# Attention and a mixture of experts on eight cores: expert rows transposed by DMA, one-hot buffers moved, weight casts in thirds

### What is the reference?

```python
def layer(x):                                   # x: (4, 4096, 1024) f32
    x = x + attn(layernorm(x))                  # 16 heads of 64, causal, K and V from a rank-128 latent
    return x + ffn(layernorm(x))

def ffn(hidden_states):
    x = hidden_states.reshape(-1, 1024)
    shared_out = silu(x @ shared_gate_w.T) * (x @ shared_up_w.T) @ shared_down_w.T   # 1024 wide
    p = softmax(x @ router_weight.T)            # 32 experts
    _, top_idx = top_k(p + e_score_bias, 6)
    top_w = take_along_axis(p, top_idx, -1)
    top_w = top_w / clip(top_w.sum(-1, keepdims=True), 1e-12)
    combine = zeros((T, 32)).at[arange(T)[:, None], top_idx].add(top_w)
    gate, up = split(einsum('th,eih->tei', x, gate_up_proj), 2, axis=-1)             # 512 each
    y = einsum('tei,ehi->teh', silu(gate) * up, down_proj)
    return einsum('teh,te->th', y, combine) + shared_out
```

### Which lines change?

Rows of a block are transposed by one DMA on SP's queue, issued two blocks ahead of use, into four buffers where there were two; TensorE's transposes, VectorE's copy and their semaphores go. The buffers behind it in SBUF move up. The one-hot buffers move to a region that holds nothing else at that time, and VectorE's wait for the stores of the normed rows comes after the one-hots instead of before. Each expert's cast is three DMAs instead of two, of 1 MB of bf16 each, with at most two in flight (before: two experts, that is four DMAs); and experts 24 to 26 are issued before GpSimd waits for the end of the output projection.

```diff
--- before.py
+++ after.py
@@ -140,8 +140,8 @@
     tB = at("tB", 79872, 512, F32)
     tC = at("tC", 81920, 512, F32)
     tD = at("tD", 83968, 512, F32)
-    ohr = at("ohr", 65536, 2 * 768, BF16)
-    ohb = at("ohb", 68608, 2 * 1536, BF16)
+    ohr = at("ohr", 158464, 2 * 768, BF16)
+    ohb = at("ohb", 161536, 2 * 1536, BF16)
     tCmp = at("tCmp", 65536, 1024, F32)
     slotf = at("slotf", 69632, 512, F32)
     fbt = at("fbt", 74752, 128, F32)
@@ -167,10 +167,10 @@
     wbytes = at("wbytes", 0, NSLOT * 2 * WROW, mybir.dt.uint8)
     wsl = wbytes[:, :].bitcast(BF16)
     xg = at("xg", 172032, 4096, BF16)
-    xT = at("xT", 180224, 2048, BF16)
-    hmb = at("hmb", 184320, 1024, BF16)
-    hTb = at("hTb", 186368, 1024, BF16)
-    ysb = at("ysb", 188416, 2048, F32)
+    xT = at("xT", 180224, 4096, BF16)
+    hmb = at("hmb", 188416, 1024, BF16)
+    hTb = at("hTb", 190464, 1024, BF16)
+    ysb = at("ysb", 192512, 2048, F32)
     cb = at("cb", 0, 4 * 7168, F32)
 
     C0 = 200704
@@ -238,7 +238,8 @@
     gath_g = [sem(f"gathg{s}") for s in range(NSLOT)]
     gath_d = [sem(f"gathd{s}") for s in range(NSLOT)]
     xg_in = [sem(f"xg_in{s}") for s in range(4)]
-    b_tp, b_xT, b_gate, b_up = sem("b_tp"), sem("b_xT"), sem("b_gate"), sem("b_up")
+    xt_in = [sem(f"xt_in{s}") for s in range(4)]
+    b_gate, b_up = sem("b_gate"), sem("b_up")
     b_silu, b_mul, b_ht, b_hT = sem("b_silu"), sem("b_mul"), sem("b_ht"), sem("b_hT")
     b_down, b_y = sem("b_down"), sem("b_y")
     y_out = [sem("y_out0"), sem("y_out1")]
@@ -315,7 +316,21 @@
             SYN.wait_ge(s_add, 2 * t + 2)
             SYN.dma_start(out=d_yout[t * 128:(t + 1) * 128, :],
                           in_=xst[:, t * 1024:(t + 1) * 1024]).then_inc(x1_out[x1_group[t]], 16)
+
+        def x_transpose(i):
+
+            SYN.wait_ge(xg_in[i % 4], 16 * (i // 4 + 1))
+            if i >= 4:
+                SYN.wait_ge(b_up, i - 3)
+            SYN.dma_start_transpose(
+                out=xT[:, (i % 4) * 1024:(i % 4 + 1) * 1024].rearrange("p (c r) -> p c r", c=8),
+                in_=xg[:, (i % 4) * 1024:(i % 4 + 1) * 1024]).then_inc(xt_in[i % 4], 16)
+
+        x_transpose(0)
+        x_transpose(1)
         for i in range(NBLK):
+            if i + 2 < NBLK:
+                x_transpose(i + 2)
             SYN.wait_ge(b_y, i + 1)
             SYN.dma_start(out=d_ys[i * 128:(i + 1) * 128, :],
                           in_=ysb[:, (i % 2) * 1024:(i % 2 + 1) * 1024]).then_inc(y_out[i % 2], 16)
@@ -587,17 +602,6 @@
                 shared_down(tb * 4 + tt)
 
 
-        def block_tp(i):
-            TEN.wait_ge(xg_in[i % 4], 16 * (i // 4 + 1))
-            if i == 0:
-                TEN.wait_ge(r_list, 1)
-            if i >= 1:
-                TEN.wait_ge(b_xT, i)
-            for cc in range(8):
-                ins = TEN.transpose(pbt[:, cc * 128:(cc + 1) * 128],
-                                    xg[:, (i % 4) * 1024 + cc * 128:(i % 4) * 1024 + (cc + 1) * 128], idn[:])
-            ins.then_inc(b_tp, 1)
-
         def w_cols(i, byte_off):
             if byte_off == 0:
                 return slot_cols(wbase[i % 2])
@@ -620,16 +624,15 @@
             ins.then_inc(b_down, 1)
 
         TEN.wait_ge(r_tab, 1)
-        block_tp(0)
         for i in range(NBLK):
             TEN.reg_load(wbase[i % 2], slott[0:1, i:i + 1])
             TEN.wait_ge(gath_g[i % NSLOT], 16 * (i // NSLOT + 1))
-            TEN.wait_ge(b_xT, i + 1)
+            TEN.wait_ge(xt_in[i % 4], 16 * (i // 4 + 1))
             if i == 0:
                 TEN.wait_ge(s_add, 32)
             if i >= 1:
                 TEN.wait_ge(b_silu, i)
-            xt0 = (i % 2) * 1024
+            xt0 = (i % 4) * 1024
             for cc in range(8):
                 ins = TEN.matmul(pbB[:, 0:512], xT[:, xt0 + cc * 128:xt0 + (cc + 1) * 128],
                                  w_cols(i, 2 * cc * 1024), start=(cc == 0), stop=(cc == 7))
@@ -640,8 +643,6 @@
                 ins = TEN.matmul(pbB[:, 512:1024], xT[:, xt0 + cc * 128:xt0 + (cc + 1) * 128],
                                  w_cols(i, 2 * (cc * 1024 + 512)), start=(cc == 0), stop=(cc == 7))
             ins.then_inc(b_up, 1)
-            if i + 1 < NBLK:
-                block_tp(i + 1)
             if i >= 1:
                 block_down(i - 1)
             TEN.wait_ge(b_mul, i + 1)
@@ -1108,13 +1109,13 @@
             VEC.tensor_scalar(out=o2[:, :, 0, :], in0=o2[:, :, 0, :], scalar1=float(t), scalar2=None, op0=ALU.mult)
             VEC.drain().then_inc(r_oh, 1)
 
-        for g in range(6):
-            VEC.wait_ge(xn_out[g], 16 * (3 if g < 4 else 2))
         for hc in range(8):
             one_hots(2 * hc)
             one_hots(2 * hc + 1)
             shared_mul(8 + hc)
         VEC.wait_ge(r_ohmm, 16)
+        for g in range(6):
+            VEC.wait_ge(xn_out[g], 16 * (3 if g < 4 else 2))
         VEC.tensor_copy(tCmp[:, 0:256], pJ[:, 0:256])
         VEC.drain()
         VEC.scalar_tensor_tensor(out=tCmp[:, 256:384], in0=tCmp[:, 0:128], scalar=128.0, in1=tCmp[:, 128:256],
@@ -1178,11 +1179,6 @@
             shared_add(h)
 
 
-        def evict_bx(i):
-            VEC.wait_ge(b_tp, i + 1)
-            VEC.tensor_copy(xT[:, (i % 2) * 1024:(i % 2 + 1) * 1024], pbt[:, 0:1024]).then_inc(b_xT, 1)
-
-        evict_bx(0)
         for i in range(NBLK):
             VEC.wait_ge(b_silu, i + 1)
             VEC.wait_ge(b_up, i + 1)
@@ -1190,8 +1186,6 @@
                 VEC.wait_ge(b_ht, i - 1)
             VEC.tensor_tensor(out=hmb[:, (i % 2) * 512:(i % 2 + 1) * 512], in0=pbB[:, 512:1024],
                               in1=hss[:, (i % 2) * 512:(i % 2 + 1) * 512], op=ALU.mult).then_inc(b_mul, 1)
-            if i + 1 < NBLK:
-                evict_bx(i + 1)
             VEC.wait_ge(b_ht, i + 1)
             if i >= 2:
                 VEC.wait_ge(b_down, i - 1)
@@ -1233,14 +1227,20 @@
         GPS.wait_ge(a_x[7], 64)
 
         def precast(e):
-            if e >= 2:
-                GPS.wait_ge(pre[e % 2], 32 * (e // 2))
-            GPS.dma_start(out=d_wg[e * 128:(e + 1) * 128, :].rearrange("p (a n) -> (p a) n", n=2048),
-                          in_=d_wallg[e * 128:(e + 1) * 128, :].rearrange("p (a n) -> (p a) n", n=2048)
-                          ).then_inc(pre[e % 2], 16)
-            GPS.dma_start(out=d_wd[e * 128:(e + 1) * 128, :].rearrange("p (a n) -> (p a) n", n=2048),
-                          in_=d_walld[e * 128:(e + 1) * 128, :].rearrange("p (a n) -> (p a) n", n=2048)
-                          ).then_inc(pre[e % 2], 16)
+
+            for q in range(3):
+                n = 3 * e + q
+                if n >= 2:
+                    GPS.wait_ge(pre[n % 2], 16 * (n // 2))
+                if q < 2:
+                    r0 = e * 128 + q * 64
+                    GPS.dma_start(out=d_wg[r0:r0 + 64, :].rearrange("p (a n) -> (p a) n", n=2048),
+                                  in_=d_wallg[r0:r0 + 64, :].rearrange("p (a n) -> (p a) n", n=2048)
+                                  ).then_inc(pre[n % 2], 16)
+                else:
+                    GPS.dma_start(out=d_wd[e * 128:(e + 1) * 128, :].rearrange("p (a n) -> (p a) n", n=2048),
+                                  in_=d_walld[e * 128:(e + 1) * 128, :].rearrange("p (a n) -> (p a) n", n=2048)
+                                  ).then_inc(pre[n % 2], 16)
 
         for e in range(24):
             precast(e)
@@ -1251,14 +1251,17 @@
         for j in range(2):
             GPS.dma_start(out=wgu[:, j * 8192:(j + 1) * 8192],
                           in_=d_wshr[:, j * 8192:(j + 1) * 8192], max_dma_last_dim=8192).then_inc(wsh_in[j], 16)
+        for e in range(24, 27):
+            precast(e)
         GPS.wait_ge(o_mm, 16)
         GPS.dma_start(out=wdn[:], in_=d_wshr[:, 16384:24576], max_dma_last_dim=8192).then_inc(wsh_in[2], 16)
-        for e in range(24, 32):
+        for e in range(27, 32):
             precast(e)
 
         def cast_ready(e):
 
-            GPS.wait_ge(pre[e % 2], 32 * (e // 2 + 1))
+            for n in (3 * e + 1, 3 * e + 2):
+                GPS.wait_ge(pre[n % 2], 16 * (n // 2 + 1))
 
         last_row = GPS.to_reg(32 * 128 - 1)
         last_tok = GPS.to_reg(NT - 1)
@@ -1307,14 +1310,14 @@
             gather_d(j)
         gather_x(3)
         for i in (4, 5, 6):
-            GPS.wait_ge(b_tp, i - 3)
+            GPS.wait_ge(xt_in[i % 4], 16)
             gather_x(i)
         for i in range(4, NBLK):
             if i + 3 < NBLK:
                 GPS.wait_ge(b_up, i)
                 gather_g(i + 3)
             if i + 3 < NBLK:
-                GPS.wait_ge(b_tp, i)
+                GPS.wait_ge(xt_in[(i + 3) % 4], 16 * ((i + 3) // 4))
                 gather_x(i + 3)
             if i + 3 < NBLK:
                 GPS.wait_ge(b_down, i)
```

### What did one profiled run look like?

How to read it: one execution, slowest core, us unless ns; L and a number is a source line. 1 busy time by engine, 2 the same in 40 slices (tenths; PEclk the granted TensorE clock), 3 DMA queues, 4 the chain that set the end, 5 groups by cost and what they waited for, 6 DMA issues and landing times.

```text
span 2231.5 us, 33036 instructions; the slowest of 8 cores (2188.9 to 2231.5 us)
## 1 busy us (share of the span) xinstructions
PE 1696.1 (76%) x9468; PEld 829.1 (37%) x9468; DVE 1028.0 (46%) x1793; ACT 934.4 (42%) x1049; POOL 546.1 (24%) x565
## 2 busy tenths in 40 slices
PE   2568788888888988772796999999999999990000
PEld 1334343333333433431342444545545545540000
DVE  4664756746657424472841222222322322324556
ACT  3658788787887994510010222222222222220000
POOL 6000000000000000000002344445444444436441
PEclk8889999999999999996997999999999999995555
DMA  8899999999999992499997788788978787439997
GB/s 217 190 114 110 110 112 111 112 111 112 109 111 113 107 205 67 99 114 115 121 124 223 245 258 299 245 285 286 317 237 287 261 293 241 129 119 301 322 330 270
DMA packets 105840, 420.01 MB, mean 188 GB/s; under 512 B 39312, under 2 KB 39696, under 8 KB 94416
## 3 DMA queue, kind: packets, MB, share of 16 engines
q0 software_dynamic: 70544, 296.42, 70.8%
q1 hardware_dynamic: 35136, 121.48, 14.7%
HBM read 741.04 MB, written 188.22 MB: 416 GB/s over the span
## 4 chain that ended last, share of the span: by engine, by line
PE 54%; DVE 13%; issue 9%; ACT 8%; DMA 7%; another core or an unknown queue 3%; POOL 3%; DVEq 3%; ACTq 1%; SPq 0%; POOLq 0%
PE pbB L634 10%; PE pbB L640 10%; PE pbS L616 9%; ACT pT L732 6%; PE pbS L429 5%; DMA cb<-ys,posu 5%; PE pbB L444 4%; PE pbt L597 3%; PE pbS L477 3%; POOL cb L1330 3%; DMA xs<-xp 2%; PE pbS L516 2%; PE pbS L526 2%; PE pbB L540 2%
## 5 line engine op out<-in xcount | busy, mean ns | idle before, releaser
L732 ACT ACTIVATE pT<-pbS 128x1024 bf16<-128x1024 f32 x544 | 540.8, 1022 | 81.9 <-PE pbS L429 67.2
L444 PE MATMUL pbB<-pT,V 128*128 128x512 bf16 (+3 forms) x1280 | 337.3, 354 | 43.9 <-DVE ysb L899 35.3
L779 ACT ACTIVATE ysb<-pbS 128x1024 f32<-128x1024 f32 x127 | 130.1, 1024 | 410.8 <-PE pbS L616 410.8
L1191 DVE TENSOR_TENSOR hmb<-pbB,hss 128x512 bf16<-128x512 f32 x127 | 87.8, 692 | 424.7 <-PE pbB L640 277.6
L634 PE MATMUL pbB<-wbytes,xT 128*128 x1016 | 244.3, 384 | 14.8 <-DVE xT L1183 9.5
L640 PE MATMUL pbB<-wbytes,xT 128*128 x1016 | 243.5, 383 | 0.0
L616 PE MATMUL pbS<-wbytes,hTb 128*128 x1016 | 240.1, 379 | 2.9 <-issue 1.9
L1238 POOL DMA_DIRECT2D wgbf<-wallg x32 | 16.1, 503 | 849.8 <-DMA wdbf<-walld 796.0
L1278 POOL DMA_INDIRECT wbytes<-wdbf,idxw x127 | 125.5, 988 | 324.1 <-PE pbS L616 294.3
L444 PEld LDWEIGHTS pbB<-pT,V 128*128 128x128 bf16 x1280 | 119.0, 99 | 165.0 <-issue 74.4
L1204 DVE SCALAR_TENSOR_TENSOR cb<-cb,wk 128x1024 f32<-128x1024 f32 x96 | 123.3, 1284 | 96.9 <-DMA cb<-ys,posu 90.9
(11 more groups left out here) (195 smaller groups left out, 2200.0 us busy)
## 6 DMA issues: line engine op xcount, KB each, us to landing
wgbf<-wallg POOLq DMA_DIRECT2D x32, 2048.0 KB, 47.3
ys<-ysb SPq DMA_DIRECT2D x127, 512.0 KB
wdbf<-walld POOLq DMA_DIRECT2D x32, 1024.0 KB, 56.6
xs<-xp SPq DMA_DIRECT2D x32, 512.0 KB, 6.1
xst<-xp SPq DMA_DIRECT2D x16, 512.0 KB, 16.8
yout<-xst SPq DMA_DIRECT2D x16, 512.0 KB, 83.7
cb<-yout SPq DMA_DIRECT2D x16, 512.0 KB, 11.3
yout<-cb SPq DMA_DIRECT2D x16, 512.0 KB
```

Of the source, the lines that this page charges most:

```text
L444: ins = TEN.matmul(pY[:, h * 512 + q0:h * 512 + q0 + w], V_P[hp % 2][:, kt * 192 + h * 64:kt * 192 + h * 64 + 128], pT[:, (s % 4) * 1024 + ...
L732: SCA.activation(out=pT[:, (s % 4) * 1024:(s % 4 + 1) * 1024], in_=pS[:, (s % 2) * 1024:(s % 2 + 1) * 1024], func=AF.Exp).then_inc(e_done, 1)
L779: SCA.activation(out=ysb[:, (i % 2) * 1024:(i % 2 + 1) * 1024], in_=pbS[:, (i % 2) * 1024:(i % 2 + 1) * 1024], func=AF.Copy).then_inc(b_y, 1)
```

### How fast was the old version?

| What | Value |
|---|---|
| Median of 3 runs | 2235.97 us (2233.42 to 2369.46) |
| Profiled execution, its own time | 2232.54 us |
| Its span on the slowest core | 2231.5 us (cores: 2188.9 to 2231.5) |
| TensorE matmul busy | 1696.1 us (76%) |
| VectorE busy | 1028.0 us (46%) |
| ScalarE busy | 934.4 us (42%) |
| GpSimd busy | 546.1 us (24%) |
| DMA, over the span | 188 GB/s on average |

### What happened to the run time?

The kernel now needs 16.5% more time.

The changed kernel took 2599.08 us (2591.14 to 2620.73, 4 runs). Against the kernel before, run beside it, the ratio is 1.1646, with a 95% interval of 1.1525 to 1.1767: 16% slower. The profiled execution took 2601.78 us and spans 2600.5 us on the slowest core, now core 0. Some executions fall into a slower state, and the ratios and the times given here leave those out. The kernels were timed on three occasions, on which the one before took 2235, 2240 and 2230 us, so a difference of 10 us between two experiments says little.

The account below looks back on a forecast made before the run. TensorE was taken to bound the block loop at 5.85 us a block, with DMA taking back part of the gain while weights stream. 2236 - 38 - 15 - 35 = 2148, put at 2150 us, range 2090 to 2300.

Parts of the forecast that it names:

- Turning a block costs 0.85 us of all engines: Block loop: turning a block by DMA moves 262 KB, estimated at 0.85 us of all engines at 307 GB/s.
- its other side: Block loop: small-packet transposes might take 3 us of the engines a block, ending near 2370 us; slower by over 2%: 0.25.
- The DMA takes back part of the gain: Block loop while weights stream: DMA's 5.75 us a block exceeds TensorE's 5.41, so 35 of the 56 us count.
- The blocks' transposes on TensorE cost 56 us in all: Block loop: eight transposes take 0.44 us of TensorE's 5.85 us a block, 56 us over 127 blocks.
- The one-hot stall of 38 us goes: Shared expert: a new buffer removes TensorE's 38.81 us idle before the first one-hot product; the whole 38 us counted.
- the other stall that I quoted: Start of the blocks: the first turned rows wait 19.83 us for a gather queued behind GpSimd's waits for output stores.
- Earlier casts give 15 us, the backlog ends 80 us sooner: Before the blocks: three experts cast at 800 to 1000 us end the cast backlog some 80 us sooner; 15 us counted.
- 53 us: Ahead of the block loop: the saving counted there, from the one-hot stall (38 us) and the earlier casts (15 us).

### Why was the prediction wrong?

**The outcome.** The prediction was 2150 us, range 2090 to 2300, and 0.65 for faster; measured were 2599 us, 1.1646 of the time before. The main cause is the transposing DMA in the block loop: with TensorE's transposes back and the rest of the change kept, the kernel ran at 0.9969 (0.9925 to 1.0014) of the time before. The DMA costs in two ways. It takes an estimated 2.0 to 2.75 us of all DMA engines a block, and it is issued too late for the time that it takes to land. Each remedy alone gave back about the same: with the transposes issued three blocks ahead instead of two the kernel took 2448.4 us, now with the DMA engines busy throughout; with a plain copy of the same bytes in their place (the rows not turned) 2457.8 us, in one run. With both edits it took 2269.9 us, 329 us less than the changed kernel. The split is not clean, since the plain copy also shortens the issue on SP.

**"Turning a block costs 0.85 us of all engines": the step that failed first.** I took the price from the last blocks of the kernel before, 262 KB at an estimated 307 GB/s, where a packet held 1.6 KB on average. For a plain copy of the same rows that was about right: 0.73 us. The transpose moves them in 1056 packets of 248 bytes on average and costs 2.0 us where the engines are 0.81 busy and 2.75 us where they are full. The Trainium skill, Advanced Engine Details and Errata, section "X-Bar Transpose (TRN2)", says that such transposes are as fast as regular DMAs; the two runs here differ, 2.0 to 2.75 against 0.73 us, and the measurement decides. The Trainium skill, DMA: Bandwidth & Descriptors, section "SDMA does more than copy", lists the transpose as one of 256-byte tiles, and the 248 bytes a packet of this trace agree. The prediction named this as its other side, small packets at 3 us a block and 2370 us, and gave it 0.25. That was about half of the cause, and its chance was too small (whether the small packets or the turning itself makes the transfer dear was not separated); its time was too low as well, since it counted only the engines' load. A kernel that turned the rows on TensorE and ran the transposes besides, with no product waiting for them, took 2474 us against 2233 without them, in one run; there the gathers had to wait for the transposes, so this too is not load alone.

**"The DMA takes back part of the gain": the step that was missing.** I added up shares and never asked when a transpose is issued and when it lands. SP issues it behind the wait for the result of the block before and its store, 8.2 us after that iteration's gate products began. It lands 8.0 us later in the median, up to 31.7 us. Two blocks must hold both, so with these figures a block takes (8.2 + 8.0) / 2 = 8.1 us, and with later issues and long landings among them it took 9.4 us, at a DMA share of only 0.81, where TensorE needs 5.4 (5.85 a block before, less 0.44 for the transposes). That a small transfer also lands late is shown by the plain copy: it costs 0.73 us of the engines and yet took 9.38 and 11.04 us at two places where TensorE waited for it, and 4.3 to 11.9 us wherever the chain passed through it. The mean DMA share of the stretch was 0.67, but during these two landings it was 0.99 and 0.90, and the gathers of weights and rows had 75.4% and 64.9% of the engines. So the copy shares the engines with a burst that the same loop has just issued; no run took the burst away, so how much of the landing it accounts for stays open.

**"The blocks' transposes on TensorE cost 56 us in all": right in size, never earned.** In the kernel with the plain copy a block in which TensorE waited for nothing took 5.41 us, as I had it. But with copy and lead both mended, and no turning at all, the kernel was still 1.0199 of the time before. Gathered rows now need a gather (12.64 us in the chain) and a second transfer (3.98 us) in series. With the products and the issues ahead of them this chain took 28.6 us for four blocks, 7.1 us a block, and a block took 6.8 us over the stretch, against 6.2 before.

**The clock.** TensorE's pauses cost more than their length. The mean granted clock was 0.99 from 1300 to 1800 us before and 0.81 after, and TensorE's busy time a block rose from 6.0 to 6.7 us although it had less to do. In the kernel with the plain copy the eight gate products behind a wait took 3.57 us at a granted clock of 0.50, the lower of its two levels, and 1.73 us at 1.00 in a block that followed another without a wait. At full clock a block of the changed kernel would have been some 1.2 us of TensorE's time shorter (6.72 less 5.56, which is the 6.00 of before without the transposes' 0.44), all else equal; that is an estimate from these two stretches.

**"The one-hot stall of 38 us goes": it went, and the time did not.** With the buffers moved alone, TensorE's stalls of 38.81 and 19.83 us became one of 58.23 us before the first block, and the kernel ran at 1.0009 of the time before. GpSimd could not gather for the blocks before the output stores had landed, which share the DMA engines with the casts. I had counted 38 us without following the chain to the next gate, which was the other stall that I quoted.

**"Earlier casts give 15 us, the backlog ends 80 us sooner": a part of it is seen, and it was paid elsewhere.** On core 5 GpSimd's first gather of weights, which waits for an output store, came at 1188.6 us before, at 1145.5 with the changed front and TensorE's transposes, and at 1128.0 in the changed kernel. But the gather of the first rows, which stands behind two more such waits, came at 1215.2, 1209.5 and 1194.9. The reason stands further ahead. Casts beside the norm delay the stores of the normed rows, ScalarE waited 42.8 us for a free buffer with the front of the change alone, and the output projection ended at 971.2 us instead of 928.9. I had called the engines free there at a share of 0.61; in the changed kernel it was 0.91 over the same stretch, and short stores paid for it. In the changed kernel the first products of the blocks came at 1197 to 1211 us on the eight cores, against first transposes at 1215 to 1225 us before; with the same front and the transposes three blocks ahead they came at 1212 to 1227 us, so the gain isn't firm. All three parts ahead of the loop together came to 0.9969 of the time before, no gain clear of the noise, where I had counted 53 us.

### What carries over to other kernels?

Price a DMA transpose from a run and not by its bytes: here it took an estimated three to four times the engine time of a copy. Judge how long a transfer takes to land by what the same loop issues at that moment, not by the mean DMA share. Before work moves from an engine to a queue, write down both its cost and its cycle: issue (behind which wait in program order), landing, use, and how many iterations lie between; if that sum divided by the iterations exceeds the period, the loop follows it. When a stall is removed, follow the path to the next thing that must be delivered: here two stalls of 38.81 and 19.83 us became one of 58.23.

### What was not expected of the hardware?

- A plain copy of 262 KB within SBUF took 0.73 us of the sixteen engines, but 9.4 to 11 us from issue to landing at two places where TensorE waited. The DMA share was 0.67 over the stretch, but 0.99 and 0.90 during these landings.
- The same transpose cost an estimated 2.0 us of the engines at a share of 0.81 and 2.75 us at 1.00, and the gathers of the software queue, the same in both kernels, 3.5 us a block at a share of 0.67 (plain copy) and 4.4 us at 1.00. So busy time seems to include waiting under load.
- SP's own time for the issue of a transpose was 1.5 us in the median (1.3 to 23.9 us in the stretch), against 0.57 us for the plain copy.
